# W_out cast in DRAM during the front stage; down's T3 in halves with its first sums next

**Trace summary.** How to read it: one execution, slowest core, us unless ns; L and a number is a source line. 1 busy time by engine, 2 the same in 40 slices (tenths; PEclk the granted TensorE clock), 3 DMA queues, 4 the chain that set the end, 5 groups by cost and what they waited for, 6 DMA issues and landing times.

```text
span 2785.9 us, 36729 instructions; the slowest of 8 cores (2755.3 to 2785.9 us)
## 1 busy us (share of the span) xinstructions
PE 2723.2 (98%) x12848; PEld 1244.3 (45%) x12848; DVE 1594.1 (57%) x1879; ACT 737.0 (26%) x1003; POOL 183.2 (7%) x291
## 2 busy tenths in 40 slices
PE   6999999999999999999999999999999999999998
PEld 4544444444444444444444444444444444444443
DVE  4332666656666666667666666652225557655765
ACT  3452233433334343333433343310000100000000
POOL 1000000000000000000000000000000011100111
PEclk9999999999999999999999999999999999999999
DMA  9842146677776755454555545569982597667793
GB/s 234 201 137 87 59 110 172 166 148 165 168 174 152 178 150 152 137 161 133 137 158 142 147 131 158 153 199 297 314 270 94 163 259 175 197 215 201 167 236 46
DMA packets 205043, 469.69 MB, mean 169 GB/s; under 512 B 16672, under 2 KB 119360, under 8 KB 178880
## 3 DMA queue, kind: packets, MB, share of 16 engines
q1 hardware_dynamic: 129936, 247.50, 28.6%
q0 software_dynamic: 40464, 138.56, 21.8%
q10 hardware_dynamic: 34464, 81.28, 12.1%
HBM read 280.47 MB, written 165.97 MB: 160 GB/s over the span
## 4 chain that ended last, share of the span: by engine, by line
PE 90%; DMA 6%; DVE 2%; issue 1%; ACT 0%; ACTq 0%; POOL 0%; DVEq 0%; SPq 0%; POOLq 0%
PE ps L394 45%; PE ps L524 21%; PE ps L333 8%; PE ps L472 8%; PE ps L435 7%; DMA Wb<-t_scr 2%; DMA a_s<-dt_scr 1%; DMA wr<-wgu 1%; DMA xp_scr<-xpr 1%; DMA xb<-x_full 1%; PE ps L319 1%; DVE Wb L1063 0%; PE ps L308 0%; DVE stat L774 0%; ACT a_s L640 0%
## 5 line engine op out<-in xcount | busy, mean ns | idle before, releaser
L524 PE MATMUL ps<-Wb,Fs 128*128 128x512 f16 x3136 | 681.0, 380 | 10.5 <-DVE vA L1140 10.5
L394 PE MATMUL ps<-X,wop 128*128 128x512 f16 x2048 | 477.4, 381 | 7.2 <-ACT sD L644 7.2
L524 PEld LDWEIGHTS ps<-Wb,Fs 128*128 128x128 f16 x3136 | 307.3, 98 | 384.1 <-issue 16.8
L394 PE MATMUL ps<-T,wop 128*128 128x512 f16 x2048 | 452.5, 379 | 0.0
L394 PEld LDWEIGHTS ps<-X,wop 128*128 128x128 f16 x2048 | 200.4, 98 | 252.8 <-issue 15.2
L394 PEld LDWEIGHTS ps<-T,wop 128*128 128x128 f16 x2048 | 200.4, 98 | 241.6 <-issue 0.2
L394 PE MATMUL ps<-T,wr 128*128 128x512 f16 x1024 | 236.6, 379 | 1.6 <-DVE sD L1007 0.6
L333 PE MATMUL ps<-X,win 128*128 128x512 f16 x1024 | 228.2, 381 | 4.0 <-ACT xpr L564 2.8
L394 PE MATMUL ps<-X,wr 128*128 128x512 f16 x1024 | 231.5, 379 | 0.0
L472 PE MATMUL ps<-wo,ysT 128*128 128x512 bf16 x1024 | 221.2, 379 | 0.0
L752 ACT ACTIVATE vA<-ps 128x512 f32<-128x512 f32 x56 | 33.4, 597 | 618.8 <-PE ps L524 618.8
(11 more groups left out here) (128 smaller groups left out, 2557.2 us busy)
## 6 DMA issues: line engine op xcount, KB each, us to landing
wr<-wgu POOLq DMA_DIRECT2D x64, 1024.0 KB, 9.7
Fs<-f_scr SPq DMA_DIRECT2D x56, 1024.0 KB, 19.5
t_scr<-wt SPq DMA_DIRECT2D x64, 512.0 KB, 6.3
f_scr<-FB SPq DMA_DIRECT2D x64, 512.0 KB, 6.0
Wb<-t_scr SPq DMA_DIRECT2D x32, 1024.0 KB, 15.6
f_scr<-SO SPq DMA_DIRECT2D x48, 512.0 KB, 6.0
Wb<-wd POOLq DMA_DIRECT2D x24, 1024.0 KB, 12.3
y_out<-ot POOLq DMA_DIRECT2D x80, 256.0 KB, 8.3
```

Of the source, the lines that this page charges most:

```text
L394: inst = TE.matmul(bank(2 * pb + h), lhs[:, kt, :], rhs[:, kt, h * 512:(h + 1) * 512], start=first and kt == 0, stop=(kt == 7), skip_group ...
L524: inst = TE.matmul(bank(base + t), F[:, kt, t * P:(t + 1) * P], W[:, kt, :], start=fresh and kt == 0, stop=(kt == 15), skip_group_check=no ...
```

**Timings so far.**

- time, median of 3 (lowest to highest): 3091.35 us (2775.93 to 3151.49)
- the profiled execution's time: 2787.69 us
- its span in the trace: 2785.9 us
- spans of the 8 cores: 2755.3 to 2785.9 us
- granted TensorE clock of the cores: 0.995 to 0.998 of full speed
- TensorE busy: 2723.2 us (98%)
- VectorE busy: 1594.1 us (57%)
- ScalarE busy: 737.0 us (26%)
- GpSimd busy: 183.2 us (7%)
- DMA, mean over the span: 169 GB/s

**Reference program.**

```python
xn = layernorm(x)                                   # x: 4 x 4096 x 2048, f32
# branch 1: linear recurrence
xp = einsum('btd,ed->bte', xn, W_in)
dt = softplus(einsum('btd,hd->bth', xp, W_dt) + b_dt)      # 32 heads
a  = exp(dt[..., None] * -exp(log_A))
ys = associative_scan over t of  s = a * s + xp
y1 = einsum('btd,ed->bte', ys, W_out)               # W_out: 2048 x 2048
# branch 2: gated ffn with int8 weights, 2048 -> 8192 -> 2048
gate = silu((xn @ w_gate) * s_gate)
up   = (xn @ w_up) * s_up
y2   = ((gate * up) @ w_down) * s_down
out  = x + y1 + y2
```

**Modification.** The 16 casts are issued in the front stage, one each third unit from unit 23 on, with the first two loads of gate weights between them. In down, T3 is formed in two halves with a semaphore of its own for the first; the first sum of block 0 stands between the halves and its other three behind them; T4 is formed right after T2, and what is left of block 0 (sums into `acc`, stores) comes behind T4. TensorE waits for the second half of T3 at the ninth matmul of product 2.

```diff
--- before.py
+++ after.py
@@ -252,6 +252,7 @@
     s_wl = [sem(f"s_wl{i}") for i in range(4)]
     s_wc = [sem(f"s_wc{i}") for i in range(4)]
     s_sd = sem("s_sd")
+    s_t3 = sem("s_t3")
     s_tr, s_xp, s_dt, s_m, s_at, s_d = (sem(n) for n in ("s_tr", "s_xp", "s_dt", "s_m", "s_at", "s_d"))
     s_nrm, s_ta, s_xpe, s_spz, s_sp, s_cp, s_g, s_a, s_sn, s_q0c, s_nA = (
         sem(n) for n in ("s_nrm", "s_ta", "s_xpe", "s_spz", "s_sp", "s_cp", "s_g", "s_a", "s_sn",
@@ -487,7 +488,7 @@
                     w_landed(TE, qi, w[k])
                 elif k == 2:
                     TE.wait_ge(s_fv, 4 * qi + 1)
-                    TE.wait_ge(s_wv, 4 * qi + 1)
+                    TE.wait_ge(s_t3, qi + 1)
                 elif k == 3:
                     TE.wait_ge(s_wv, 4 * qi + 3)
                 elif k == 4:
@@ -521,6 +522,8 @@
                     else:
                         TE.wait_ge(s_rd, rd_no(qi, 2, t))
                     for kt in range(16):
+                        if k == 2 and t == 0 and kt == 8:
+                            TE.wait_ge(s_wv, 4 * qi + 1)
                         inst = TE.matmul(bank(base + t), F[:, kt, t * P:(t + 1) * P], W[:, kt, :],
                                          start=fresh and kt == 0, stop=(kt == 15),
                                          skip_group_check=not fresh)
@@ -1060,8 +1063,13 @@
                       in1=Fs[f[2]][:, :, :]).then_inc(s_fv, 1)
         w_landed(VE, qi, w[2])
         w_landed(VE, qi, w[3])
-        VE.tensor_sub(out=Wb[w[2]][:, :, :], in0=Wb[w[3]][:, :, :],
-                      in1=Wb[w[2]][:, :, :]).then_inc(s_wv, 1)
+        VE.tensor_sub(out=Wb[w[2]][:, 0:8, :], in0=Wb[w[3]][:, 0:8, :],
+                      in1=Wb[w[2]][:, 0:8, :]).then_inc(s_t3, 1)
+        dve_free0(qi, 0)
+        VE.tensor_sub(out=Wb[w[2]][:, 8:16, :], in0=Wb[w[3]][:, 8:16, :],
+                      in1=Wb[w[2]][:, 8:16, :]).then_inc(s_wv, 1)
+        for t in range(1, 4):
+            dve_free0(qi, t)
 
     def dve_T2(qi):
         w = w_slots(qi)
@@ -1102,6 +1110,16 @@
     def dve_store(n, src):
         col = out_tile(n)[1]
         VE.tensor_mul(out=ot[n % NOT][:, :], in0=src, in1=sdb[:, col:col + QW]).then_inc(s_o, 1)
+
+    def dve_free0(qi, t):
+        set_b = 4 * (1 - qi % 2)
+        v, src = vA[:, t, :], bank(set_b + t)
+        VE.wait_ge(s_d, 28 * qi + 4 * BLK_K[0] + t + 1)
+        VE.wait_ge(s_sn, 12 * qi + t + 1)
+        if qi == 0:
+            VE.tensor_add(out=acc[0][:, 0, t, :], in0=v, in1=src).then_inc(s_rd, 1)
+        else:
+            VE.tensor_add(out=v, in0=v, in1=src).then_inc(s_rd, 1)
 
     def dve_tile(qi, j, t):
         set_a, set_b = 4 * (qi % 2), 4 * (1 - qi % 2)
@@ -1132,12 +1150,17 @@
         v = (vB if j == 2 else vA)[:, t, :]
         src = bank((set_a if j == 2 else set_b) + t)
         VE.wait_ge(s_sn, 12 * qi + (0, 8, 4)[j] + t + 1)
+        if qi == 0 and j == 0:
+            VE.wait_ge(s_rd, rd_no(qi, j, t))
+            VE.engine_nop().then_inc(s_us, 1)
+            return
         if qi == 0:
             vchain(VE.tensor_add(out=a, in0=v, in1=src))
             VE.engine_nop().then_inc(s_rd, 1)
             VE.engine_nop().then_inc(s_us, 1)
             return
-        VE.tensor_add(out=v, in0=v, in1=src).then_inc(s_rd, 1)
+        if j:
+            VE.tensor_add(out=v, in0=v, in1=src).then_inc(s_rd, 1)
         VE.wait_ge(s_rd, rd_no(qi, j, t))
         if qi in (2, 3):
             VE.tensor_add(out=a, in0=a, in1=v).then_inc(s_us, 1)
@@ -1162,9 +1185,9 @@
         for qi in range(7):
             dve_S3_T3(qi)
             dve_T2(qi)
+            dve_T4(qi)
             for t in range(4):
                 dve_tile(qi, 0, t)
-            dve_T4(qi)
             dve_S2_S1_T1_S4(qi)
             for j in (1, 2, 3):
                 for t in range(4 if j < 3 or qi else 0):
@@ -1266,17 +1289,19 @@
                 GP.wait_ge(s_xp, 2 * et - 8)
             GP.dma_start(out=win_b[et][:, :],
                          in_=winT[et].rearrange("p k c -> p (k c)")).then_inc(s_win[et], 16)
-        GP.wait_ge(s_xp, 32)
-        pool_w(0)
-        GP.wait_ge(s_nrm, 18)
-        pool_w(1)
+        for i in range(16):
+            GP.wait_ge(s_xp, 23 + 3 * i)
+            if i == 3:
+                pool_w(0)
+            if i == 11:
+                GP.wait_ge(s_nrm, 18)
+                pool_w(1)
+            pool_wo(i)
         for g in range(1, NG):
             if g + 1 < NG:
                 pool_w(g + 1)
             if g in SCAN_AT:
                 pool_ys(SCAN_AT[g])
-            if 10 <= g < 26:
-                pool_wo(g - 10)
         GP.wait_ge(s_m, 12 * NG)
         GP.wait_ge(s_fo, 64)
         GP.wait_ge(s_f0, 32 * 16)
```

**Forecast.** TensorE was taken as the bound, idling only for a late operand or PSUM bank. Terms -10.5 - 7 + 2 = -15.5 us, from 2787.69 us profiled and a lowest time of 2775.93, gave 2766 us, range 2752 to 2786.

**After the run.** The kernel needs nearly the same time, 0.47% less.

The changed kernel took 2764.05 us (median; lowest 2761.64), and beside the kernel before its ratio is 0.9953, 95% interval 0.9935 to 0.997: some 13 us (8 to 18 by the interval), 0.5% faster. Some executions of both kernels ran with one die at a lower granted clock (3151.29 us for one of the changed kernel); they are what makes the median before 3091.35 us, and they stand in no comparison here.

The account below looks back on a forecast made before the run.

Parts of the forecast that it names:

- the base: The starting time of the forecast: 2787.69 us for the profiled execution, beside a lowest time of 2775.93 us.
- Down's waits, 10.5 us: Down, third product of a round: TensorE's 4 waits for VectorE's first sums, longest 4.6 us, would all vanish.
- The share given to the halves: Down: with T3 halved and the sum next, first bank and first half are ready 6.7 us sooner.
- T4, now earlier: Down: T4, moved ahead of the stores, ends at 2605.5 and is due at 2607.5, in time by 2 us.
- ScalarE's late copy: Gate stage: ScalarE's copy into sD is 7.2 us late, as its scan operand loads slowly under the casts' traffic.
- Down's gain of 10.5 us: Down: the whole 10.5 us of TensorE's waits for the first sums was counted as gain.
- The gate's gain of 7 us: Gate stage, 600 to 1090 us: without the casts, 7 of TensorE's 9.5 us of idle time come back.
- The front would pay 2 us: Front, units 23 to 68: DMA share rises from 0.40 to about 0.85, buffers absorb most, charge 2 us.
- The casts' DMA time: Front: the casts bring about 69 us of full DMA time into units 23 to 68, some 150 us.
- The fear that each cast would hold TensorE back for 4.3 us: Front: 16 casts each delay an xp store or x load, TensorE pays all, 2839 us; slower by over 2%: 0.05.
- the sum: Whole kernel: down -10.5, gate -7 and front +2 make -15.5 us.

**Why the prediction was right about the waits and wrong about their sizes.**

The main cause of the gain: TensorE no longer stands still in down and in the gate stage. In down VectorE had formed T3 and T2 (4.42 us each) before the sum that frees the first bank, which stopped TensorE four times, 10.5 us in all, on the slowest core; with VectorE's new order in down alone (T3 in halves, the first sums ahead of T2, T4 right behind it) and the casts where they were, down took 677.0 us on every core and the kernel 0.9976 of the time before (0.9961 to 0.9992). In the gate stage the casts held back the loads of the scan's operand and of the gate weights; with the casts alone moved, the gate stage took 1527.9 to 1530.1 us on every core, against 1528.2 to 1540.4 before, and the kernel 0.9985 (0.9967 to 1.0004). Both together gave 0.9953 (0.9935 to 0.997), some 13 us.

The step that failed is the sizing of the gain. The waits of the slowest core in one profiled execution were taken as what the kernel's time would lose. For that core the terms were too small, since the lower clock after a wait was left out: 15.5 us were expected net, and the two traces differ by 25.3. For the kernel's time the forecast was too large: 2787.69 to 2766 us is 21.7 us, and 13 us (8 to 18) were measured, because the base was an execution at the top of its kind's range.

Point by point:

- Down's waits, 10.5 us, would vanish, since T2's 4.42 us and half of T3 leave the path to the first sum. Right, all of it. The share given to the halves was not needed: with T3 in one piece down took the same 677.0 us on all cores. That T2's 4.42 us leave the path was right; T4 had to move ahead with it, as in its old place it would have been some 4.8 us late for its product (an estimate from the trace before).
- T4, now earlier, would be in time by 2 us. Right, with 4 us in the trace after.
- ScalarE's late copy comes from a scan operand that loads slowly beside the casts. Right: ScalarE's waits for it fell from 56.6 to 2.3 us on core 3, and TensorE's for the late copy from 7.2 us to none. A second path was overlooked: late gate weights held VectorE's sums of them, and through these TensorE, 1.8 us.
- Down's gain of 10.5 us was undersized for core 3: down fell by 14.5 us. Waits were counted, and what the clock does after them was not. In the kernel before, the granted clock was at 0.50 for a while after each of the two long waits (4.58 and 4.48 us), and each cost 1.7 us beyond itself. In the kernel's time the same term was too large: the new order alone gave 0.24%, some 7 us (2 to 11). TensorE: Matmul & The Clock Gate, in Part 1 (The HAM clock gate), one of the pages of the Trainium skill, says that the array's clock is gated at 1.2 GHz when it has been idle and let through at 2.4 GHz when it has been busy; the trace agrees, with 0.50 and 1.00.
- The gate's gain of 7 us was undersized for core 3 too: 12.4 us. Of it 8.5 us were idle time, not 7, and the other 3.9 us were slower matmuls, as the 16 that took 6.55 us behind a wait of 3.01 us. In the kernel's time the casts alone gave 0.15%, some 4 us, with an interval that includes no gain.
- The front would pay 2 us. The trace shows no such charge: on core 3 the front ended 0.75 us later (319.41 to 320.16 us), on core 7 1.5 us later and on the other six 2 to 5 us earlier, at a DMA share on core 3 of 0.94 in 90 to 160 us and 0.54 in 160 to 320. The stores of xp took 6.1 us to land, not 2.7, and TensorE still had no idle time in 90 to 325 us. The casts' DMA time, put at 69 us, was some 83 us by what the gate stage lost (0.17 of 490 us). The fear that each cast would hold TensorE back for 4.3 us did not come true.
- The base was too high, and the sum was not carried through: 2787.69 - 15.5 is 2772, and the forecast of 2766 leaned on the lowest time before, 2775.93, as well. The profiled execution lay above all others of its kind. Seventeen executions of the kernel before that ran beside the experiments took 2769.56 to 2786.55 us, their median 2779.77; the changed kernel's four took 2761.64 to 2764.32. So on a typical execution the change is worth 13 us, though between the two traces it was 25.3. Against its own base the forecast ratio was 2766 / 2787.69 = 0.992, and the measured one 0.9953. The forecast of 2766 came within 2 us of the 2764.05 measured by luck, because two errors met: terms too small for the profiled core, and a base too high for a typical execution.

What the sum left out on this side is that the time is that of the slowest of 8 cores. The waits before differed from core to core: down's were 10.5 and 9.6 us on cores 3 and 5, about 5 on cores 0 and 6, and none on the other four. Moving the casts alone took nearly all of the gate's loss from every core and still gained only 0.15%, since the slowest core was then one with 6.9 us of waits in down. After the whole change the cores end within 6.6 us of each other, where they had been 30.6 us apart.

**What to carry to other kernels.**

Where one engine is 98% busy, order the helper's work by when the busy engine needs each result: the short operation that frees a bank goes ahead of the long one that is due a product later, and what now stands last is checked against its own due time. Put bulk copies where the loads beside them have slack in buffers, not beside a load on which an in-order engine waits with work for the busy engine behind it. Read the waits of all cores, add what the clock takes after each long wait, and take the base from several executions rather than from the profiled one.

**What the runs showed of the hardware.**

On core 3 of the kernel before, a wait of TensorE of 3.0 to 4.6 us cost 1.7 us or more beyond itself through the lower clock after it, while waits of 0.64 and 0.84 us cost nothing to speak of: 7.7 us in all between the two traces, on top of 17.6 us of idle time. The length of the wait alone does not decide it. Here are 320 matmuls behind a wait of 2.06 us (core 0 before the change) and behind one of 2.27 us (core 6 with the casts alone moved):

```profile
2687.30 70.91 PE L524 MATMUL ps<-Wb,Fs 128*128 128x512 f16 x320 [2.06 <-DVE vA L1140]
2685.54 69.23 PE L524 MATMUL ps<-Wb,Fs 128*128 128x512 f16 x320 [2.27 <-DVE vA L1140]
```

In the first 2 us behind the shorter wait the granted clock was 0.52, near the lower level, and behind the longer one 1.00. So the shorter wait cost 1.7 us more and the longer one nothing; what decides it was not found out.

In down the waits fell on one core of each of the pairs (0,1), (2,3), (4,5) and (6,7), in both traces with the old order: on cores 0, 3, 5 and 6 before, on 1, 2, 4 and 6 with the casts alone moved, and never on both. The core that was ahead in its pair, by 3.0 to 7.9 us at the start of down, had none. After the change core 3, the later of its pair, could start T3 21.6 us into round 5, and core 2 after 12.1 us, as its timeline shows (core 2's round began at 2063.26 + 5 x 96.72 = 2546.9):

```profile
2558.99 2.29 DVE L1066 TENSOR_TENSOR Wb<-Wb,Wb 128x4096 f16<-128x4096 f16 x1 [2.19 <-DMA Wb<-t_scr]
2564.33 0.69 DVE L1122 TENSOR_TENSOR vA<-vA,ps 128x512 f32<-128x512 f32 x1 [3.05 <-PE ps L527]
```

HBM Reference, in its section Specifications (TRN2), says in the Trainium skill that two cores share the bandwidth of one memory domain. The pattern agrees with that, but no run here had one core of a pair at rest, so the cause was argued and not shown.
